# A fill behind every gather, and fewer semaphore increments on VectorE

### Which function is being tuned?

```python
def reference(x, src, dst, edge_weight, W1, W2, gamma, beta, router_w, w1, b1, w2, b2):
    # x: 12500 x 256; 212500 edges
    def spmm_plus_eye(rows, cols, vals, X):
        return segment_sum(vals[:, None] * X[cols], rows, 12500) + X
    h = layernorm(x) @ W1
    h = batchnorm_relu(spmm_plus_eye(src, dst, edge_weight, h), gamma, beta)
    x = x + spmm_plus_eye(src, dst, edge_weight, h @ W2)
    t = layernorm(x)
    p = softmax(t @ router_w.T)
    rw, re = top_k(p, 2)                      # weights scaled to sum 1
    combine = zeros(12500, 8).at[rows, re].set(rw)
    out = t
    for e in range(8):
        out = out + combine[:, e:e+1] * (gelu(t @ w1[e] + b1[e]) @ w2[e] + b2[e])
    return x + out
```

### What was edited?

GpSimd writes zeros to 128 unused columns of a table behind each gather, and each of these fills waits for the one before it. On VectorE several consecutive instructions now share one semaphore increment, made by the last of them: in the layer norm, in the router, and in the accumulation of the experts' outputs, whose semaphore `moe` now counts pairs of blocks and not blocks. Whoever waits for it has the count halved.

```diff
+        rest = tabT[:, 5160 - P:5160]
...
-        idxr = sem_1("idxr")
+        idxr, paced = sem_1("idxr"), sem_1("paced")
...
                 e.indirect_dma_start(B.G[c % GRL], None, of, bass.IndirectOffsetOnAxis(ap=tab3[:, m, 0:1].bitcast(I32), axis=0)
                                      ).then_inc(gatl[c % GRL], 16)
+                if c >= 1:
+                    e.wait_ge(paced, c)
+                e.memset(rest, 0.0).then_inc(paced, 1)
...
-                    e.wait_ge(moe, 2 * l2_before(t - 2, NEXP))
+                    e.wait_ge(moe, l2_before(t - 2, NEXP))
...
-                        e.wait_ge(moe, 2 * (q - 1))
+                        e.wait_ge(moe, q - 1)
...
                 for j in range(n):
-                    own.done(e.bn_stats(stats[:, 6 * j:6 * j + 6], X[:, j * F:(j + 1) * F]))
+                    m = e.bn_stats(stats[:, 6 * j:6 * j + 6], X[:, j * F:(j + 1) * F])
+                own.done(m)
                 e.wait_ge(own.s, own.n)
                 for j in range(n):
-                    own.done(e.bn_aggr(v[:, 2 * j:2 * j + 2], stats[:, 6 * j:6 * j + 6]))
+                    m = e.bn_aggr(v[:, 2 * j:2 * j + 2], stats[:, 6 * j:6 * j + 6])
+                own.done(m)
...
                 for j in range(n):
-                    own.done(e.max(m8[:, j, :], p8[:, j, :]))
+                    m = e.max(m8[:, j, :], p8[:, j, :])
+                own.done(m)
...
                 for j in range(n):
-                    own.done(e.max_index(ix[:, 8 * j:8 * j + 8], m8[:, j, :], p8[:, j, :]))
+                    m = e.max_index(ix[:, 8 * j:8 * j + 8], m8[:, j, :], p8[:, j, :])
+                own.done(m)
...
-                own.done(e.tensor_scalar(r(120), r(4), 0.5, 0.5, ALU.mult, ALU.add))
+                e.tensor_scalar(r(120), r(4), 0.5, 0.5, ALU.mult, ALU.add)
...
                 for j in range(n):
-                    own.done(e.tensor_scalar(g0[:, j, :], ...
-                    own.done(e.tensor_scalar(g1[:, j, :], ...
+                    e.tensor_scalar(g0[:, j, :], ...
+                    m = e.tensor_scalar(g1[:, j, :], ...
+                own.done(m)
...
-                    e.wait_ge(moe, 2 * l2_before(i, ex))
+                    e.wait_ge(moe, l2_before(i, ex))
...
                     for j in range(h, h + 2):
...
-                        e.scalar_tensor_tensor(a, psum[4 + q % 2][0:R, (j - h) * F:(j - h + 1) * F], C[:, 8 * j + ex:8 * j + ex + 1], a,
-                                               ALU.mult, ALU.add).then_inc(moe, 1)
+                        m = e.scalar_tensor_tensor(a, psum[4 + q % 2][0:R, (j - h) * F:(j - h + 1) * F], C[:, 8 * j + ex:8 * j + ex + 1], a,
+                                                   ALU.mult, ALU.add)
+                    m.then_inc(moe, 1)
```

More of the change, by code:

```diff
@@ L1953, in first @@
                 for j in range(n):
-                    own.done(e.tensor_scalar(g0[:, j, :], iota_f[0:R, 0:8], ixf[:, j, 0:1], rt[:, 120 + j:121 + j], ALU.is_equal, ALU.mult))
-                    own.done(e.tensor_scalar(g1[:, j, :], iota_f[0:R, 0:8], ixf[:, j, 1:2], rt[:, 124 + j:125 + j], ALU.is_equal, ALU.mult))
+                    e.tensor_scalar(g0[:, j, :], iota_f[0:R, 0:8], ixf[:, j, 0:1], rt[:, 120 + j:121 + j], ALU.is_equal, ALU.mult)
+                    m = e.tensor_scalar(g1[:, j, :], iota_f[0:R, 0:8], ixf[:, j, 1:2], rt[:, 124 + j:125 + j], ALU.is_equal, ALU.mult)
+                own.done(m)
                 e.wait_ge(own.s, own.n)
```

### What does the profiler show before the change?

How to read it: one execution, slowest core, us unless ns; L and a number is a source line. 1 busy time by engine, 2 the same in 40 slices (tenths; PEclk the granted TensorE clock), 3 DMA queues, 4 the chain that set the end, 5 groups by cost and what they waited for, 6 DMA issues and landing times.

```text
span 4626.6 us, 83922 instructions
## 1 busy us (share of the span) xinstructions
PE 3828.6 (83%) x26914; PEld 3346.5 (72%) x26914; DVE 3301.2 (71%) x8596; ACT 2957.3 (64%) x6463; POOL 2841.5 (61%) x2961
## 2 busy tenths in 40 slices
PE   1688888888789998965688888888888888888888
PEld 1688788778677777744577777777777777777778
DVE  8788888888688888855466666666666666666656
ACT  3688888889777777753455555555555555555555
POOL 0477777767566565646666666666666666666551
PEclk9999999999899999976798998988998989999989
DMA  8788888888799898963333333333333333333221
GB/s 237 278 315 309 310 316 308 304 316 293 272 308 305 296 315 292 311 189 116 93 98 101 107 100 98 106 98 99 108 101 102 106 100 108 102 102 106 79 82 30
DMA packets 308791, 857.91 MB, mean 185 GB/s; under 512 B 47937, under 2 KB 133018, under 8 KB 305852
## 3 DMA queue, kind: packets, MB, share of 16 engines
q0 software_dynamic: 140032, 442.58, 29.1%
q1 hardware_dynamic: 166148, 396.53, 26.8%
q10 hardware_dynamic: 2172, 13.35, 0.8%
HBM read 545.71 MB, written 306.56 MB: 184 GB/s over the span
## 4 chain that ended last, share of the span: by engine, by line
PE 54%; DVE 16%; issue 12%; ACT 8%; another core or an unknown queue 4%; DMA 4%; POOL 2%; SPq 0%; ACTq 0%; DVEq 0%; POOLq 0%
PE ps L1765 11%; PE ps L1744 10%; PE ps L1635 4%; PE ps L1464 3%; PE ps L893 2%; DVE S L1410 2%; PE ps L1639 2%; PE ps L1637 2%; PE ps L894 2%; PE ps L862 2%; DMA L<-msgd 2%; PE ps L851 2%; ACT A L959 2%; DVE low L1414 2%
## 5 line engine op out<-in xcount | busy, mean ns | idle before, releaser
L1550 POOL DMA_INDIRECT G<-h,tabT x1440 | 1461.7, 1015 | 828.8 <-issue 383.3
L1843 ACT ACTIVATE ps<-ps,b1T 128x500 f32<-128x500 f32 (+1 forms) x432 | 266.8, 618 | 780.4 <-remote 462.9
L959 ACT ACTIVATE A<-ps,A 128x256 f32<-128x256 f32 x1728 | 689.4, 510 | 83.1 <-PE ps L894 78.7
L1010 POOL DMA_INDIRECT msgd<-A,tabT x432 | 551.5, 1277 | 285.9 <-ACT A L959 169.8
L1616 ACT ACTIVATE gH<-G,tabT 128x256 fp32r<-128x256 f32 x960 | 449.0, 500 | 186.8 <-remote 64.1
L1994 DVE SCALAR_TENSOR_TENSOR X<-ps,X 125x256 f32<-125x256 f32 x800 | 347.0, 477 | 283.2 <-remote 239.5
L893 PE MATMUL ps<-winH,DT 128*128 128x256 f32 x1728 | 474.2, 306 | 51.8 <-issue 18.5
L1596 DVE SCALAR_TENSOR_TENSOR gL<-G,tabT,gH 128x256 fp32r<-128x256 f32 x960 | 442.3, 479 | 80.7 <-ACT gH L1616 52.8
L894 PE MATMUL ps<-winL,DT 128*128 128x256 f32 x1728 | 437.3, 285 | 0.0
L1637 PE MATMUL ps<-gH,s 128*125 128x256 f32 x1067 | 349.8, 329 | 63.1 <-issue 30.6
L893 PEld LDWEIGHTS ps<-winH,DT 128*128 128x128 f32 x1728 | 333.8, 193 | 60.6 <-issue 37.7
(11 more groups left out here) (333 smaller groups left out, 11094.8 us busy)
## 6 DMA issues: line engine op xcount, KB each, us to landing
L<-msgd SPq DMA_DIRECT2D x400, 520.0 KB, 5.6
A<-sbd SPq DMA_DIRECT2D x54, 861.0 KB
msgd<-A SPq DMA_DIRECT2D x100, 325.0 KB
G<-h,tabT POOLq DMA_INDIRECT x1440
winR<-h SPq DMA_DIRECT2D x108, 128.0 KB
A<-in_x SPq DMA_DIRECT2D x10, 1120.0 KB
h<-A ACTq DMA_DIRECT2D x10, 1120.0 KB
acc<-h SPq DMA_DIRECT2D x10, 1120.0 KB
```

Source lines behind the costliest of these rows:

```text
L959: e.activation(M[:, n, 0:F], psum[4 + v % 4][:, (n % 2) * F:(n % 2 + 1) * F], ACT.Identity, scale=M[:, n, F + 2:F + 3]).then_inc(evc, 1)
L1010: e.indirect_dma_start(msgd, bass.IndirectOffsetOnAxis(ap=idxI[g % 4][:, t:t + 1], axis=0), msg[g % 3][:, t * 4 * RW:(t + 1) * 4 * RW], No ...
L1550: e.indirect_dma_start(B.G[c % GRL], None, of, bass.IndirectOffsetOnAxis(ap=tab3[:, m, 0:1].bitcast(I32), axis=0)).then_inc(gatl[c % GRL], 16)
```

### How fast was the old version?

| | |
|---|---|
| time, median of 3 runs | 4235.37 us (4234.43 to 4245.16) |
| the profiled execution's span | 4626.6 us |
| TensorE busy | 3828.6 us, 83% |
| VectorE busy | 3301.2 us, 71% |
| ScalarE busy | 2957.3 us, 64% |
| GpSimd busy | 2841.5 us, 61% |
| the 1440 gathers into G / the 160 into W1s | mean 1015 ns / 999 ns |
| mean granted clock of TensorE | 0.925 |
| HBM traffic | 184 GB/s over the span |

### Faster or slower?

The edit cost 2.8% of the run time.

The kernel takes 4359.95 us after the change (median of 4 runs, 4356.59 to 4364.82), against 4239.67 us before in the same comparison: ratio 1.0279, 95% interval 1.0264 to 1.0294. That is 120 us slower.

The account below looks back on a forecast made before the run. The prediction took TensorE to set the pace in the last stage. Its terms summed as about 4235 + 2 - 2, giving a forecast of 4235 us, range 4195 to 4290.

Parts of the forecast that it names:

- The price of a fill: Between two last-stage gathers on GpSimd: start spacing 1.31 us instead of 1.26 unhindered, 1.45 to 1.55 us with stretched fills.
- Who sets the pace: Last stage: TensorE sets the pace, busy 344 to 351 us of every 400, with a gather every 1.53 us.
- the 20 buffers ahead: Last stage: with these, TensorE doesn't see the fills' small delay; 0 to +15 us, the likeliest 0.
- the slack that the prediction saw: GpSimd in the last stage: busy only 263 to 268 us of every 400, a gather every 1.53 us.
- Fills stretched by VectorE: Last stage, GpSimd: beside a working VectorE a fill may take 0.2 us longer.
- the strongest way to slower: Last stage: stretched fills make a gather every 1.6 us, GpSimd becomes the limit, about 4310 us; chance of slower 0.32.
- The increments: VectorE's chain and accumulation: fewer events, waits shorter only by one or two pipeline ends per block group; 0 to -10 us.
- Spaced gathers that ease TensorE's issue: Way to faster: spaced gathers disturb TensorE's issue less, whose gaps make 12% of the chain of waits; chance of faster 0.29.

### Why was the prediction wrong?

**The main cause.** The change makes the kernel 120 us slower (ratio 1.0279) because GpSimd's gathers already set the pace of the last stage, and a fill of 128 columns takes longer than the idle gap between two gathers. With the fills alone put into the kernel before, the ratio was 1.0281 (4369.39 against 4253.06 us); with the shared increments alone it was 1.0001. The kernel before was profiled a second time, with a span of 4242.1 us that fits its timed runs. In the stretch from 2600 to 3800 us a gather starts every 1.319 us in that trace and every 1.399 us in the kernel after (858 gathers in 1200 us). The parts give the same: 0.222 us of fill and 0.163 us of gap behind it replace 0.305 us of gap, which is 0.080 us more. 1610 gathers times 0.080 is 129 us, against 120 us measured. Over the whole stage, from the first gather's start to the last one's, it is 2179.4 us before and 2298.1 us after, 119 us more.

TensorE's granted clock fell as well, from 0.97 in that stretch to 0.95, and to 0.92 with fills of 330 columns. It isn't needed for the account: from 2600 to 3800 us GpSimd had only the fixed gap in front of its gathers in all these traces and waited for nobody, TensorE included, so its own spacing gives the time.

**The price of a fill: right in kind, low in size.** The prediction put the fill into the gap between two gathers and came to 1.31 us instead of 1.26 for two gathers that follow each other unhindered, 0.05 us more. The trace has 1.35 for such a pair, and the mean rose by 0.08 us; 0.03 of the difference is the fill's own duration, 0.22 us where it took 0.19 at the start of the kernel. With the mean gather of 1.015 us the prediction's own numbers add to 1.37 us, near the 1.399 measured. It named 1.45 to 1.55 us instead, for fills stretched by up to 0.2 us (its numbers add to 1.57 for those).

The Trainium skill, Perfetto Trace Analysis, section "GPSIMD Engine Instruction", says to time such instructions by the spacing of their starts, since their recorded spans are unreliable. The traces here agree: 0.96 us is recorded for a gather, and the spacing is 1.26 us with nothing between two of them and still 1.26 us with a fill of one column there.

**Who sets the pace: wrong, the step that failed.** The prediction said that TensorE sets the pace, at a gather every 1.53 us, and that a delay of 0.05 us is hidden by the 20 buffers ahead; so it put the fills at 0 to +15 us. Alone they cost 116 us. Buffers ahead hide a late gather; they don't hide a lower rate. And GpSimd had no slack: in the second trace of the kernel before, its idle time in front of a gather is 0.305 us, just the gap. Leaving one gather in eight out of the kernel before took 215 us off (ratio 0.95), with TensorE then busy 396 to 398 us of every 400. With slack on GpSimd that would have brought nothing.

**Where the slack came from.** The trace that the prediction was read from had a span of 4626.6 us, and the timed runs took 4235 us. The same kernel profiled again had a span of 4242.1 us. I knew of the 9% and read the pace off the long trace all the same. Of the 384 us between the two spans 345 lie between the first and the last gather, some 0.2 us for each of 1610; that is the slack that the prediction saw. The numbers at hand held enough to doubt it: taken off the 1.53 us, most of the missing 390 us leaves some 1.3 us for a gather, which is what GpSimd needs for it. What disturbed that execution isn't settled: much of its idle time in front of gathers was ended by TensorE's matmuls and by "remote" (an event that the profile ascribes to no engine or queue of this core), and TensorE's own gaps there stood under "issue".

**Fills stretched by VectorE: it didn't happen.** The prediction allowed for 0.2 us more a fill, since a 128x12 copy on GpSimd had a mean of 0.58 us in another stage where single ones took 0.19. The fills of the last stage took 218 to 345 ns, with a mean of 222. The side on which the time came out was named as the strongest way to slower, at about 4310 us, above the range's end of 4290, with GpSimd as the new limit; but by that way the fills had to be stretched first. At their plain length they were enough.

**The increments: right.** 0 to -10 us was forecast, and the ratio with them alone was 1.0001 (0.9985 to 1.0016), which can't tell 0 from -6 us.

**Spaced gathers that ease TensorE's issue: not seen.** This was the prediction's way to a faster kernel. With a fill of one column the ratio was 1.0006, and with longer ones the time rose with the fill: 128 columns gave 1.0279, 330 columns 1.0777. A gather every 1.527 us in the last of these, against 1.319 us, is 335 us over 1610 gathers; the medians are 321 us apart (4574.95 and 4253.9 us).

### What carries over to other kernels?

Before slack is read off a trace, compare its span with the timed runs: here they differed by 9%, the idle time in the trace wasn't that of the timed kernel, and a second profile showed it. An engine that makes one thing after another with a constant gap between them is at its full rate even if its busy share is low, 77% for GpSimd here: count starts in a stretch, and ask whether anything but the constant gap is ever in front of them. The Trainium skill, Perfetto Trace Analysis, section What "DMA-bound" means, lists the issuing engine's sequencer track, when it is solid DMA slices, among the things that can bind a DMA-bound kernel. Here the issuing engine was the limit too, and each gather left out of the last stage gave back 1.10 us, but its track wasn't solid: there were 0.305 us in front of each gather.

### What did the runs show of the hardware?

- The gap of 0.30 us between two indirect DMAs on GpSimd has room for another instruction: a fill of one column (0.12 us) took its place with no change in the spacing, 0.19 us then being left behind it; behind fills of 128 and 330 columns (0.22 and 0.39 us) the gap is 0.16 us.
- A gather's mean duration on GpSimd varied between runs, from 2600 to 3800 us: 1015 to 1027 ns with one every 1.32 to 1.33 us, 1041 with one in eight left out and one every 1.34 us, 1018 with fills of 128 columns and one every 1.40 us, 979 with fills of 330 columns and one every 1.53 us. The spacing alone doesn't set it: in the first, disturbed trace of the kernel before they came every 1.53 us as well and took 1015. The shortest took 951 to 962 ns, by trace and by where it wrote. What sets it no run separates.
- One profiled execution of a kernel on one core took 9% longer than its timed runs, and the next one of the same kernel 0.2% less than the median that it was run beside (4243.84 and 4253.06 us).
